# An edge convolution on one core: three block products in place of four

**Profiler page.** How to read it: one execution, slowest core, us unless ns; L and a number is a source line. 1 busy time by engine, 2 the same in 40 slices (tenths; PEclk the granted TensorE clock), 3 DMA queues, 4 the chain that set the end, 5 groups by cost and what they waited for, 6 DMA issues and landing times.

```text
span 2151.5 us, 11666 instructions
## 1 busy us (share of the span) xinstructions
PE 756.8 (35%) x2731; PEld 400.0 (19%) x2731; DVE 1294.7 (60%) x1819; ACT 386.2 (18%) x537; POOL 1291.8 (60%) x1262
## 2 busy tenths in 40 slices
PE   8817999910100540000005777740001991000000
PEld 2203555500100210000003433420000660000000
DVE  9936888679121329992997999999805901580000
ACT  0034656531000000210011211111100550010000
POOL 7845777777777778375017777300771067277776
PEclk9958999965555675555557999975555896555555
DMA  3094333341000020101011111101001100100000
GB/s 109 24 372 161 112 119 119 102 178 60 3 15 3 13 72 7 67 13 69 0 62 43 34 34 38 28 9 60 13 13 63 51 20 13 64 11 13 12 13 11
DMA packets 63255, 119.55 MB, mean 56 GB/s; under 512 B 26541, under 2 KB 46382, under 8 KB 60790
## 3 DMA queue, kind: packets, MB, share of 16 engines
q1 hardware_dynamic: 12118, 59.49, 7.0%
q0 software_dynamic: 40064, 18.67, 5.2%
q10 hardware_dynamic: 11040, 41.06, 5.2%
HBM read 61.47 MB, written 57.66 MB: 55 GB/s over the span
## 4 chain that ended last, share of the span: by engine, by line
POOL 51%; issue 18%; DVE 16%; PE 8%; DMA 5%; ACT 1%; SPq 0%; DVEq 0%; POOLq 0%; ACTq 0%; PEldq 0%
POOL bufG L659 9%; POOL out L746 9%; POOL bufG L737 9%; POOL bufG L667 6%; POOL landing L672 6%; PE ps L761 4%; POOL xd L648 3%; POOL cand_feeders L667 3%; DMA xs<-in_x 2%; POOL messages L672 1%; DVE bufB L1481 1%; PE ps L991 1%; POOL short_slots L672 1%; DVE bufA L1469 1%; POOL e_t L667 1%
## 5 line engine op out<-in xcount | busy, mean ns | idle before, releaser
L667 POOL DMA_INDIRECT bufG<-edge_table,x_src_i x138 | 132.8, 962 | 305.6 <-DMA edge_table<-xd 161.9
L737 POOL DMA_INDIRECT bufG<-edge_table,src_slot_i x196 | 194.0, 990 | 173.2 <-DMA edge_table<-xd 112.2
L648 POOL DMA_INDIRECT xd<-in_x,dst_i x196 | 245.8, 1254 | 62.1 <-issue 59.1
L659 POOL DMA_INDIRECT bufG<-node_records,src_i x196 | 199.3, 1017 | 101.9 <-issue 62.9
L746 POOL DMA_INDIRECT out<-xd,node_i x196 | 196.0, 1000 | 103.5 <-issue 62.1
L672 POOL DMA_INDIRECT landing<-bufG,x_own_i x138 | 133.9, 970 | 42.0 <-issue 42.0
L927 PE MATMUL ps<-w2c_sb,bufN 128*128 128x384 f32 x392 | 140.3, 496 | 13.7 <-DVEq L2155 9.8
L1571 DVE TENSOR_TENSOR xs<-xs,bufG 128x1344 f32<-128x1344 f32 (+1 forms) x15 | 22.0, 1465 | 191.7 <-DMA bufG<-landing 190.4
L842 PE MATMUL ps<-bufB,link_f 128*128 128x32 f32 x10 | 3.2, 411 | 343.2 <-DVEq L1643 264.5
L2156 DVE TENSOR_REDUCE ring_rows<-bufB 128x64 f32<-128x1024 f32 x98 | 117.0, 1205 | 0.0
L1132 ACT ACTIVATE bufA<-xd 128x1344 f32<-128x1344 f32 (+1 forms) x15 | 18.6, 1246 | 485.5 <-DVE xd L1510 429.5
(11 more groups left out here) (464 smaller groups left out, 2270.5 us busy)
## 6 DMA issues: line engine op xcount, KB each, us to landing
bufB<-in_x ACTq DMA_DIRECT2D x27, 512.0 KB, 3.9
out<-bufB ACTq DMA_DIRECT2D x25, 512.0 KB, 2.7
edge_table<-xd SPq DMA_DIRECT2D x12, 672.0 KB, 3.0
bufG<-landing SPq DMA_DIRECT2D x12, 672.0 KB, 5.9
node_records<-bufA SPq DMA_DIRECT2D x4, 1700.0 KB, 9.4
node_records<-bufG SPq DMA_DIRECT2D x4, 1700.0 KB, 9.9
bufN<-in_wt_cols ACTq DMA_DIRECT2D x30, 224.0 KB, 3.5
bufG<-in_x SPq DMA_DIRECT2D x4, 1600.0 KB, 12.5
```

The lines of the kernel that those rows point to most:

```text
L648: pool.indirect_dma_start(xd[:, c, :], None, x[0:NR, :], bass.IndirectOffsetOnAxis(ap=dst_i[:, c:c + 1], axis=0)).then_inc(xd_landed if c ...
L659: pool.indirect_dma_start(bufG[:, c * RW:(c + 1) * RW], None, rec, bass.IndirectOffsetOnAxis(ap=src_i[:, c:c + 1], axis=0)).then_inc(recor ...
L667: pool.indirect_dma_start(dest(c), None, table, bass.IndirectOffsetOnAxis(ap=idx[:, c:c + 1], axis=0)).then_inc(landed, 16)
L737: pool.indirect_dma_start(bufG[:, c * D:(c + 1) * D], None, tables[2], bass.IndirectOffsetOnAxis(ap=src_slot_i[:, c:c + 1], axis=0)).then_inc(
```

**Old kernel.**

| | before |
|---|---|
| time, median of 3 runs | 2154.56 us (2154.35 to 2155.66) |
| profiled execution: time, span | 2153.33 us, 2151.5 us |
| busy VectorE (DVE), GpSimd (POOL) | 1294.7 us, 1291.8 us |
| busy TensorE (PE), ScalarE (ACT) | 756.8 us, 386.2 us |
| stretch of the convolution in the trace | about 1140 to 1440 us |
| VectorE, TensorE busy in its window 1200 to 1300 us | 97.54 us, 76.26 us |

**Reference program.**

```python
src, dst = (edge_index[0], edge_index[1])
R = jax.nn.relu(abs_distances[:, None] @ w1 + b1) @ w2 + b2      # (edges, 384)
Y = spherical_harmonics(rel_vec)
Fj = features[src]                                               # 8 scalars, 8 vectors of 3
...
                Rb = R[:, r_off:r_off + sz].reshape(E, mo, mi, n_lf)
                ...
                    acc = acc + _NORM[i] * jnp.einsum('euv,ef,evi,ofi->euo', Rb[..., k], Yf, Fb, C)
msg = jnp.concatenate(msg_blocks, axis=-1)
out = out.at[dst].add(msg)
x = _layernorm(x + out, axis=-1)
```

**Change tried.** The product across the edge, with blocks S and T of the weights and features a and b, was Sa, Ta, S(-b), T(-b) side by side. It is now three products whose results are turned back with three vectors. The weights T - S, -(T + S) and S are prepared once, so TensorE makes 448 weights per edge instead of 384. The features across the edge are three (their sum is made by six more matmuls of 112 columns in the same step on TensorE), in place of the negated copy. VectorE's two multiplies of 128x256 become one of 128x384. The reduction of 128x1024, 16 at a time, becomes two, of 128x512 (16 at a time) and 128x384 (8 at a time). Turning back takes four multiplies and four sums instead of three.

```diff
-        w2c_sb = sb("w2c_sb", [P, R_DIM])
+        w2c_sb = sb("w2c_sb", [P, 7 * MULT * MULT])
...
-        turned_ps, out_ps = ps[:, 6, 0:UV], ps[:, 7, 0:UV]
+        turned_ps, across_ps, out_ps = ps[:, 6, 0:UV], ps[:, 6, UV:UV + U * MULT], ps[:, 7, 0:UV]
...
-                    mm(ps[:, 2 * ((k // 2 + par) % 3) + k % 2, 0:R_DIM], hid[s][:, c * P:(c + 1) * P], w2c_sb[:],
+                    mm(ps[:, 2 * ((k // 2 + par) % 3) + k % 2, 0:R_ALL], hid[s][:, c * P:(c + 1) * P], w2c_sb[:],
...
                 for k in range(3):
                     ins = mm(turned_ps, id_sb[:], turned_in.rearrange("p (f i) -> p f i", i=3)[:, :, k],
                              start=k == 0, stop=k == 2)
+                across = turned_in.rearrange("p (c m v i) -> p c m v i", c=U, m=3, i=3)
+                for k in range(6):
+                    ins = mm(across_ps, id_sb[:], across[:, :, 1 + k // 3, :, k % 3], start=k == 0, stop=k == 5)
                 ins.then_inc(turned_in_summed, 1)
 
             def sum_out(i):
-                pe.wait_ge(turned_out_ready, 3 * i + 3)
-                for m in range(3):
-                    ins = mm(out_ps, id_sb[:], turned_out[:, m * UV:(m + 1) * UV], start=m == 0, stop=m == 2)
+                pe.wait_ge(turned_out_ready, 4 * i + 4)
+                for m in range(4):
+                    ins = mm(out_ps, id_sb[:], turned_out[:, m * UV:(m + 1) * UV], start=m == 0, stop=m == 3)
...
-                A(feats[par][:, :, 4 * MULT:FW], by_col[:, :, MULT:2 * MULT], ACT.Copy, scale=-1.0)
+                A(feats[par][:, :, 4 * MULT:FW], across_ps.rearrange("p (c f) -> p c f", c=U), ACT.Copy)
...
+                    sym, turn = w2_x[:, :, 2, :], w2_x[:, :, 1, :]
+                    link(V.tensor_tensor(w2_x[:, :, 0, :], turn, sym, ALU.subtract))
+                    link(V.scalar_tensor_tensor(out=turn, in0=turn, scalar=-1.0, in1=sym, op0=ALU.mult, op1=ALU.subtract))
...
+            link(V.tensor_tensor(relv[:], frame[:, :, 1], frame[:, :, 2], ALU.add))
...
-                    V.tensor_tensor(turned_5[:, :, m], xg[:, :, MULT:D].rearrange("p j (v i) -> p j v i", i=3),
+                    V.tensor_tensor(turned_5[:, :, -m % 3], xg[:, :, MULT:D].rearrange("p j (v i) -> p j v i", i=3),
...
-                    for o in range(2):
-                        multiplied[q] = note(V.tensor_tensor(
-                            prods[q % 3][:, :, (4 + 2 * o) * MM:(6 + 2 * o) * MM].rearrange("p c (u f) -> p c u f", u=MULT),
-                            rr[:, :, 4 * MM:R_DIM].rearrange("p c (u f) -> p c u f", u=MULT),
-                            f[:, :, (2 + o) * MULT:(4 + o) * MULT].unsqueeze(2).to_broadcast([P, 2, MULT, 2 * MULT]),
-                            ALU.mult))
+                    multiplied[q] = note(V.tensor_tensor(
+                        prods[q % 3][:, :, 4 * MM:R_ALL].rearrange("p c (u f) -> p c u f", u=MULT),
+                        rr[:, :, 4 * MM:R_ALL].rearrange("p c (u f) -> p c u f", u=MULT),
+                        f[:, :, 2 * MULT:FW].unsqueeze(2).to_broadcast([P, 2, MULT, 3 * MULT]), ALU.mult))
...
+                    note(V.tensor_reduce(
+                        sums[h][:, 2 * q:2 * q + 2, 0:2 * MULT],
+                        prods[q % 3][:, :, 0:4 * MM].rearrange("p c (k f) -> p c k f", f=2 * MULT), AX.X, ALU.add))
                     summed[q] = note(V.tensor_reduce(
-                        sums[h][:, 2 * q:2 * q + 2].rearrange("p c m u -> p c (m u)"),
-                        prods[q % 3].rearrange("p c (k f) -> p c k f", f=2 * MULT), AX.X, ALU.add))
+                        sums[h][:, 2 * q:2 * q + 2, 2 * MULT:5 * MULT],
+                        prods[q % 3][:, :, 4 * MM:R_ALL].rearrange("p c (k f) -> p c k f", f=MULT), AX.X, ALU.add))
...
-                for m in range(3):
-                    V.tensor_tensor(out_5[:, m], sums[h][:, :, 1 + m, :].unsqueeze(3).to_broadcast([P, U, MULT, 3]),
-                                    frame[:, bass.ds(group * U, U)][:, :, m, :].unsqueeze(2).to_broadcast([P, U, MULT, 3]),
-                                    ALU.mult).then_inc(turned_out_ready, 1)
+                fr = frame[:, bass.ds(group * U, U)]
+                by_u = sums[h][:, :, 2 * MULT:5 * MULT].rearrange("p c (u x) -> p c u x", x=3)
+                for m, (value, vector) in enumerate((
+                        (sums[h][:, :, MULT:2 * MULT], fr[:, :, 0, :]), (by_u[:, :, :, 0], fr[:, :, 1, :]),
+                        (by_u[:, :, :, 1], fr[:, :, 2, :]), (by_u[:, :, :, 2], relv[:, bass.ds(group * U, U), :]))):
+                    V.tensor_tensor(out_5[:, m], value.unsqueeze(3).to_broadcast([P, U, MULT, 3]),
+                                    vector.unsqueeze(2).to_broadcast([P, U, MULT, 3]), ALU.mult).then_inc(turned_out_ready, 1)
```

More of the change, by code:

```diff
@@ L341, in gnn_kernel @@
         feats = [t.rearrange("p (c f) -> p c f", f=FW) for t in feats]
-        sums = [t.rearrange("p (c m u) -> p c m u", c=U, u=MULT)
-                for t in rooms(ring_rows[:].rearrange("p h r -> p (h r)"), 0, *[(U, 4, MULT)] * 2)]
-        *prods, turned_out = rooms(bufB, 9 * T, *[(2, 8 * MM)] * 3, (3, U, MULT, 3))
+        sums = [t.rearrange("p (c k) -> p c k", c=U)
+                for t in (*rooms(ring_rows[:].rearrange("p h r -> p (h r)"), 0, (U, 5, MULT)),
+                          *rooms(bufN, 4 * C7 * P + U * (2 * FW + 9 * MULT), (U, 5, MULT)))]
+        R_ALL = 7 * MM
+        *prods, turned_out = rooms(bufB, 9 * T, *[(2, R_ALL)] * 3, (4, U, MULT, 3))
         prods = [t.rearrange("p (c k) -> p c k", c=2) for t in prods]
         UV = U * 3 * MULT
-        turned_ps, out_ps = ps[:, 6, 0:UV], ps[:, 7, 0:UV]
+        turned_ps, across_ps, out_ps = ps[:, 6, 0:UV], ps[:, 6, UV:UV + U * MULT], ps[:, 7, 0:UV]
         DW = NB * D
@@ L1197, in conv_out @@
                 out_c = A_dj[:, :, bass.ds(i * U, U)]
-                A(out_c[:, 0:MULT, :].rearrange("p u c -> p c u"), sums[par][:, :, 0, :], ACT.Copy)
+                A(out_c[:, 0:MULT, :].rearrange("p u c -> p c u"), sums[par][:, :, 0:MULT], ACT.Copy)
                 A(out_c[:, MULT:D, :].rearrange("p w c -> p c w"), out_ps.rearrange("p (c w) -> p c w", c=U),
@@ L1442, in beside @@
                     w2_m = w2c_sb[0:HID + 1, 0:4 * MULT * MULT].rearrange("p (c u t v) -> p c u t v", c=2, u=MULT, t=2)
-                    w2_x = w2c_sb[0:HID + 1, 4 * MULT * MULT:R_DIM].rearrange("p (u t v) -> p u t v", u=MULT, t=2)
+                    w2_x = w2c_sb[0:HID + 1, 4 * MULT * MULT:R_ALL].rearrange("p (u x v) -> p u x v", u=MULT, x=3)
                     link(V.tensor_scalar(w2_m[:, 0, :, 0, :], w2_l[0], norm[0] * w000 * y0, None, ALU.mult))
@@ L1447, in beside @@
                     link(V.tensor_scalar(w2_x[:, :, 1, :], w2_k[:, :, :, 1], f_turn, None, ALU.mult))
-                    for dest, f in ((w2_m[:, 1, :, 1, :], f_along), (w2_x[:, :, 0, :], f_across)):
+                    for dest, f in ((w2_m[:, 1, :, 1, :], f_along), (w2_x[:, :, 2, :], f_across)):
                         link(V.tensor_scalar(dest, w2_k[:, :, :, 2], f, None, ALU.mult))
@@ L2097, in _ @@
             turned_5 = turned_in.rearrange("p (c m v i) -> p c m v i", c=U, m=3, i=3)
-            out_5 = turned_out.rearrange("p (m c u i) -> p m c u i", m=3, c=U, i=3)
+            out_5 = turned_out.rearrange("p (m c u i) -> p m c u i", m=4, c=U, i=3)
             dve.sem_inc(r_used, U // 2)
```

**Forecast.** VectorE was taken to bound the convolution, busy 97.54 of 100 us. Thirteen groups give 10 us, the last 1.4 us, and longer sums and preparation give back about 5 us: 2148 us, range 2138 to 2172.

**Effect.** The kernel needs nearly the same time, 0.39% more.

The changed kernel takes 2164.49 us, the median of 5 runs (2161.42 to 2165.68); the kernel before takes 2154.88 us beside it. The ratio is 1.0039, with a 95% interval of 1.0027 to 1.005. The change makes the kernel slower.

What follows compares the result with a forecast made beforehand.

Steps and rivals of the forecast that it cites:

- VectorE's saving: On VectorE, per group: about 1.9 us less over seven pairs, 0.45 us more for the fourth turning back, about 1.4 saved.
- the place: TensorE sums the next group's turned features and makes two weight columns before VectorE's multiply two pairs later; wait 0.19 us.
- the clock: In TensorE's sum: full clock after a pause of about 1.9 us, against 0.56 after 3.02 us; if it falls, 2171 us.
- the old part then takes about 1.8 us: In TensorE's sum of turned features: the existing part falls from 3.57 to about 1.8 us at full clock.
- The term for the added records: In TensorE's sum: twelve more records at 0.13 us each, the cadence of short ones, take 1.6 us.
- 5.1 us: On TensorE: old part of the sum, added records and two columns of weights together take about 5.1 us.
- VectorE's two pairs: VectorE's work while TensorE sums and makes weights: it offers 4.25 us, leaving a wait of about 0.85 us.
- a gain of 0.8 us a group: Per group of the convolution: about 0.8 us gained after VectorE's wait of about 0.85 us; thirteen groups give 10 us.
- the forecast's sum: Whole kernel: thirteen groups give 10 us, the last 1.4; longer first sum, last sum and preparation give back about 5.
- The wider weights: On TensorE: the weights grow by a sixth, counted within the chain of about 5.1 us.

**Why the prediction was wrong.**

The prediction was a gain of about 7 us, to 2148 us; the kernel lost 9.6 us, to 2164.49 us.

**The main cause of the slower time.** The six matmuls that add up the features across the edge, twelve records a group, stand in TensorE's order between VectorE's turning of the next group's features and the weights that VectorE waits for two pairs later. There was no slack there, since VectorE already waited about 0.2 us a group. In the changed kernel it waits 2.12 us, 1.83 us of it for these records. With these matmuls left out of the changed kernel the time is 2141.07 us, 23.4 us less, and the wait is 0.28 us in the groups in which TensorE's clock stays full; put alone into the kernel before, they make it 25.3 us slower, 2180.29 us. That is more than all that VectorE saves, about 1.5 us in each of 14 groups. The forecast had counted these records on this path; what it had too small is the sum in front of them (below).

**Right: VectorE's saving.** About 1.4 us a group were forecast, from one multiply fewer, a fourth turning back and two reductions at about the price of one. A group took about 20.54 us with 0.24 us of wait before, and 20.95 us with 2.12 us of wait in the typical group after. Without the waits that is 20.30 against 18.83 us, a saving of 1.5 us.

**Right: the place; and, in part by luck, the clock.** The forecast named the right wait and the right chain: the sum of the turned features on TensorE, two columns of weights, VectorE's multiply. It also said that TensorE, with a shorter pause before the sum, would keep its full clock, and it did: the pause fell from 3.0 to 1.3 us, and the granted clock in the sum rose from 0.56 to 1.00, in eleven of the twelve sums that followed so short a pause; in the other it fell within the sum. The pause alone does not decide it, though: with the six matmuls left out TensorE paused as long, and the clock fell in nine of twelve such sums.

**The step that failed: "the old part then takes about 1.8 us".** The old part is the six records that add up the three coordinates of the turned features, as before the change. At the full clock they were taken to need half of the 3.57 us that they took at 0.56. They took 2.75 us at a granted clock of 1.00. They read every third element, 12 bytes apart. With the features side by side the same records took 1.80 us at the same clock, and the twelve added ones 1.33 instead of 1.83 us. The term for the added records, 1.6 us at the cadence of short matmuls elsewhere, was too small for the same reason, by 0.2 us. Together with the weights the chain took 6.35 us, from the end of VectorE's turning at 1307.07 to its multiply at 1313.42, and not 5.1 us; VectorE's two pairs offered 4.3 us, as forecast. So the wait came to 2.12 and not 0.85 us, and a gain of 0.8 us a group became a loss of 0.4 us in a typical group and 0.53 us on average. Outside the twelve groups the forecast's sum lost about 3 us and the profiled execution 1.8 us, so the miss lies in the groups.

The page "Advanced Engine Details and Errata" of the Trainium skill, section "SBUF Cachelines", says that accesses to the on-chip memory need at least two hits on a line of 16 bytes for full speed. The traces agree as far as they go: the strided records took 2.75/6 = 0.46 us each and the neighbouring ones 1.80/6 = 0.30 us, both at a granted clock of 1.00. No run here has another stride, so the line of 16 bytes itself is not shown.

**Why the rows of before did not show it.** At half clock the stride costs nothing that can be seen: in the kernel before, the strided sum took 3.57 us at 0.56, and the last sum of the values turned back, which reads neighbours, took 3.52 us after a pause of 9.26 us, at 0.54. The first sum, after a pause of about 71 us and at 0.50, took 3.73 us with the stride and 3.73 us with the features side by side. At 1.00 the two forms part. With 448 columns of weights alone in the kernel before, the clock held in some groups, and the strided sum took 2.93 us there too; the sum of the values turned back took 1.96 us.

**The layout is enough to turn the sign.** With the turned features side by side and all else as changed, the kernel takes 2150.62 us, 0.2% less than before (interval 0.1% to 0.3%). That is close to the 2148 us forecast, though not by the forecast's sum: VectorE's strided writes, which it did not have, then cost 0.55 us a group.

**The wider weights are a small part, and one that was forecast.** Weights of 448 columns alone, in the kernel before, left the time at 2154.06 us, a ratio of 0.9995 (0.9985 to 1.0005). Where the sum ran at the lower clock, VectorE waited about 0.2 us longer a group; in four groups the clock held, and they were 0.6 us shorter than the others. In the changed kernel the two columns of weights take 1.71 us until VectorE's multiply, against 1.50 us before, both at a granted clock of 1.00: 0.2 us a group, which the forecast's 5.1 us already had.

**What to carry to other kernels.**

Before work is moved from the busiest engine to an idler one, ask which wait between the two ends last, and lay the added work on that chain and not on the idle share: TensorE was idle a quarter of the time, and still twelve short records, 1.8 us a group, cost 25 us. A duration measured at half clock need not halve at the full one: from a clock of about 0.55 to 1.00 the strided sum went from 3.57 to 2.92 us, that of neighbours from 3.52 to 1.96 us. The row to take has the same shape, the same stride and the clock that will hold. When a layout is turned so that one engine reads neighbours, price the strided writes of the other: here they took back 0.55 us a group.

**What was not expected of the hardware.**

- A float32 matmul of 336 columns that reads every third element took 0.46 us a record at the full clock, 0.30 us with neighbours. At half clock the two forms took alike, 3.57 and 3.52 us for six.
- VectorE's multiply of 336 elements took 0.63 us of busy time with a strided output (each element written lies 336 elements from the last) instead of 0.45 us; by the mean of one instruction, 0.733 instead of 0.503 us.
- The clock fell after equal pauses in some groups and not in others. In the changed kernel without the added sums, TensorE paused 1.28 us before twelve sums, and the granted clock of the sum was 1.00 in the first three and about 0.8 in the other nine; with the wider weights alone, the pause was 2.59 us, and sums took 3.58 or 2.93 us. What chose between them stays open. It probably moves the runs of the kernel without the added sums between 2135.71 and 2149.12 us.
